# A recurrence without the filler matmuls beside its even blocks

## The chip, the cores and the metric

The kernel runs on the 8 cores of one Trainium2 chip. Each core has a tensor engine (TensorE, PE in the profile, with its weight loads as PEld), VectorE (DVE), ScalarE (ACT), GpSimd (POOL) and SyncE (SP, which issues transfers). The engines run side by side and wait for each other on semaphores. The metric is the device time of the slowest core, in microseconds, as the median of several runs.

## The reference

The program is a small decoder: six sublayers on a batch of 16 sequences of 128 tokens with 128 channels, each followed by a residual addition and a layer norm. The second sublayer is the one that matters here. It is a recurrence over the 128 tokens, for each of the 16 batches b with its own 128 x 128 matrix W:

```
def step(W, x_t):
    pre = jnp.einsum('boi,bi->bo', W, x_t)
    y_t = jax.nn.sigmoid(pre)
    dW = jnp.einsum('bo,bi->boi', y_t, x_t) - (y_t ** 2)[..., None] * W
    W_new = W + lr * dW
    return (W_new, y_t)
```

Here `x_t` is the input at token t, `W` starts as the context of that batch, and `lr` is 1/128. The first sublayer is an attention with 16 heads; the later four are a gated dense layer, two attentions and a mixture of experts.

## The kernel before

All eight cores do the first attention and the recurrence for all 16 batches. After that each core takes only its own two batches. The stages are separated by a barrier of all engines: `part_ends()` (lines 76 to 79) clears the semaphores and calls `nc.all_engine_barrier()`, and the call at line 1773 stands behind the recurrence.

The recurrence never forms W. It keeps y and the running products of the factors (1 - lr y^2), the coefficients `CF`, and works in 16 blocks of 8 tokens. Every engine has a function `slot(k, j)`, called for k = 0 to 15 with j = k % 2, so that its instructions stand in the order in which it runs them.

Within a block the 8 steps are a chain of small operations. DVE makes the input of the sigmoid (`PN`, a scan at L1023), ScalarE the sigmoid (L950), its square (L955) and a copy (L956), DVE and GpSimd update the rows of the later steps, and DVE applies the decay to the coefficients (`decay`, L1015). The last decay of a block raises `fin_ready` for the last time in that block.

At a block's boundary PE comes in. It waits for `fin_ready` and `cy_ready`, transposes the coefficients (L859), ScalarE copies the result (L945), and PE makes the near products of the next block from it (L863 and L864). DVE has meanwhile multiplied the prepared inputs with the last coefficients (`t0`, L996, which waits for `rp_ready` in an even block and for `rpb_ready` in an odd one) and adds both (L1005), which gives the first sigmoid of the block its input.

The rest of PE's work prepares later blocks:
- in an even block (j = 0) it transposes U (L869), makes one product for the following odd block (L878), then the gram products of the next blocks (L833);
- in an odd block, after the near products, it starts the accumulation for the next pair of blocks with two products (L840 and L841), adds the far products, one call for each batch (L904, each two instructions in the trace), with the transpose of U among them, and closes with L908, which raises `rp_ready` for the next even block. Blocks 1 and 15 have no far products.

`keep_clock` (L137 to L139) issues products of a tile of zeros with itself into a bank that nobody reads until it is written again; these are the fillers. In the recurrence they are issued by `beside_steps(k, steps)`: for each step s it waits for the y of that step and issues 8 fillers of 128 columns. Even blocks from 2 to 14 call it for steps 4 to 7, at the end of PE's work, and block 15 calls it for all eight steps. Ahead of them PE waits once for `rest_ready`, since the fillers write the bank of the near products `np1`, which DVE reads at L1046.

The next stage starts on PE with transposes of Y for two groups of four batches (`outputs`, L1216), 12 wide fillers of 512 columns, and the transposes of the third group.

Of the kernel before, what the change touches and what calls it, by code (L numbers as in the profile page):

```python
# [16 lines left out]
B, S, D = 16, 128, 128  # L17
# [21 lines left out]
C = 8  # L39
# [14 lines left out]
def need(eng, sem, value):  # L54

    if value <= 0:
        return
    eng.wait_ge(sem, value)


def decoder_program(nc, a, out):
    with ExitStack() as ctx:
# [74 lines left out]
        def keep_clock(bank_ap, times, columns=4 * P):  # L137
            for _ in range(times):
                nc.tensor.matmul(bank_ap, still[:, 0:P], still[:, 0:columns], start=True, stop=True)  # L139
# [405 lines left out]
        def recurrence(XTt, YT, more_loads):  # L545
# [22 lines left out]
            RESTS = C - 2  # L568
            with ExitStack() as scope:
# [20 lines left out]
                with ExitStack() as inner:  # L590
# [10 lines left out]
                    @block.sync  # L601
                    def _(sp):
                        sp.dma_start(same[:], a["same"]).then_inc(c_loaded, 16)
                        for dst, name in more_loads:
                            sp.dma_start(dst[:], a[name]).then_inc(moe_landed, 16)
                        sp.wait_ge(c_loaded, 16)

                        sp.wait_ge(far_gram_kept, quads)
                        for k in range(1, NBLK):
                            sp.dma_start(gstore[k], GF[C * k:C * k + C, C * k:C * k + C, :]).then_inc(g_stored[k > GFIRST], 16)  # L610
# [121 lines left out]
                def lps(what, shape):  # L732
                    return scope.enter_context(nc.psum_tensor(f"rec_{what}", shape, F32))
# [15 lines left out]
                np1, utp = lps("np1", [P, D]), lps("utp", [P, D])  # L749
# [7 lines left out]
                def blocks(eng, slot):  # L757
                    for k in range(NBLK):
                        slot(k, k % 2)
# [67 lines left out]
                @block.tensor  # L827
                def _(pe):
                    def grams(k, j):
                        need(pe, gram_kept, k - 1)  # L830
                        if k == 1:
                            pe.wait_ge(gb_kept, 1)
                        nc.tensor.matmul(gp[j][:, 0:3 - j, :], XTt[:, C * k:C * k + C, :].rearrange("p t b -> p (t b)"),  # L833
                                         XTt[:, C * k + C:C * k + (4 - j) * C, :], start=True, stop=True).then_inc(gram_ready, 1)

                    pe.wait_ge(prod_ready, 1)
                    nc.tensor.matmul(gbp, lrs[:], prod[:], start=True, stop=True).then_inc(gb_ready, 1)

                    def w0x(t):
                        nc.tensor.matmul(rp[:], identR[:], W0X[0][:, :, t], start=True, stop=False, skip_group_check=True)  # L840
                        return nc.tensor.matmul(rp[:], identR[:], W0X[1][:, :, t], start=False, stop=False, skip_group_check=True)  # L841

                    w0x(slice(0, 2 * C)).then_inc(rpb_ready, 1)
                    grams(0, 0)

                    def beside_steps(k, steps):
                        for s in steps:

                            pe.wait_ge(y_ready, C * k + s + 1)
                            keep_clock(np1[:], 8, D)  # L850

                    def slot(k, j):
                        first_pair = k < 2
                        after_a_block = not (first_pair and k == 0)
                        if after_a_block:

                            pe.wait_ge(fin_ready, C * k)
                            pe.wait_ge(cy_ready, C * k)
                            nc.tensor.transpose(ctp, coefs(1 - j, slice(1, 1 + C)).rearrange("p s b -> p (s b)"),  # L859
                                                ident[:]).then_inc(ct_ready, 1)  # L860
                            pe.wait_ge(masked_ready, k)
                            pe.wait_ge(ct_kept, k)
                            nc.tensor.matmul(np0, cTk[:, 1 - j, :], gm[1 - j][:, 0, 0:3 * B], start=True, stop=True).then_inc(near_ready, 1)  # L863
                            nc.tensor.matmul(np_rest, cTk[:, 1 - j, :], gm[1 - j][:, 0, 3 * B:], start=True, stop=True).then_inc(near_ready, 1)  # L864
                        def transpose_u():

                            pe.wait_ge(u_ready, k)
                            need(pe, ut_kept, k - 1)
                            nc.tensor.transpose(utp[:], U[:].rearrange("p s b -> p (s b)"), ident[:]).then_inc(ut_ready, 1)  # L869

                        if j == 0:
                            if after_a_block:
                                transpose_u()
                            if after_a_block:

                                pe.wait_ge(t0_ready, k)
                                pe.wait_ge(ut_kept, k)
                                nc.tensor.matmul(rp[:, :, C:2 * C], uTk[:, 1, :], gm[1][:, 1, :].rearrange("p (t b) -> p b t", b=B),  # L878
                                                 start=False, stop=True, skip_group_check=True).then_inc(rpb_ready, 1)
                            grams(k + 1, 1)  # L880
                            if k < NBLK - 2:
                                grams(k + 2, 0)
                            if after_a_block:

                                pe.wait_ge(rest_ready, RESTS * k + 1)
                                beside_steps(k, range(4, C))
                            return
                        if k == NBLK - 1:

                            pe.wait_ge(rest_ready, RESTS * k + 1)  # L890
                            beside_steps(k, range(0, C))
                            return
                        if first_pair:
                            transpose_u()

                        pe.wait_ge(t0_ready, k)
                        ins = w0x(bass.ds(C * k + C, 2 * C))
                        if not first_pair:
                            for half_ in ut_landed:
                                pe.wait_ge(half_, 8 * (k - 1))  # L900
                            for b in range(B):
                                if b == 2:
                                    transpose_u()
                                ins = nc.tensor.matmul(rp[:, b, :], UT[:, b, :], GF[:, C * k + C:C * k + 3 * C, b],  # L904
                                                       start=False, stop=False, skip_group_check=True)
                        ins.then_inc(far_ready, 1)
                        pe.wait_ge(ut_kept, k)
                        nc.tensor.matmul(rp[:], uTk[:, 0, :], gm[0][:, 1:3, :].rearrange("p h (t b) -> p b (h t)", b=B),  # L908
                                         start=False, stop=True, skip_group_check=True).then_inc(rp_ready, 1)

                    blocks(pe, slot)

                @block.scalar
# [938 lines left out]
```

## Time and profile before

| | us |
|---|---|
| median of 3 runs (lowest, highest) | 537.1 (536.45, 537.74) |
| time of the profiled execution | 538.94 |
| its span on the slowest core (core 2) | 537.1 |
| spans of the cores 0 to 7 | 532.8, 536.3, 537.1, 535.3, 530.8, 535.6, 532.4, 533.9 |
| busy on core 2: PE, PEld, DVE, ACT, POOL | 450.2, 350.0, 392.9, 384.1, 170.4 |

The span goes from the first to the last instruction of a core; the time of an execution also holds what lies around it. A busy share is an average over stages with different limits: PE's includes the fillers. The recurrence lies between about 260 and 401 us on core 2. The granted clock (PEclk) is the share of TensorE's full speed that its throttle grants; it takes two levels, 0.50 (1.2 GHz) and 1.00 (2.4 GHz), and a value between them in a row is a stretch in which it changed.

### The profile page before, as it was taken

The page shows a single profiled execution, that of the slowest core. Times are in us where ns is not written, and L with a number is a line of the kernel's source. Part 1 is how long each engine was busy: PE and PEld are TensorE (multiplying, and loading weights), DVE is VectorE, ACT ScalarE, POOL GpSimd, SP SyncE. Part 2 cuts the span into 40 slices and gives each one's busy share as a digit, 9 for nine tenths or more (in the row PEclk, how much of TensorE's full clock was granted, in tenths as well). Part 3 has the DMA queues.
Part 4 walks back from the last instruction along what each step waited for, and adds up shares of the span by engine and source line. Part 5 has one row for each costly group of instructions (what it writes and reads, how often), then busy time and mean ns, then how long its engine had stood idle before and what let it go on. Part 6 is the DMA issues. An engine that isn't in the chain of part 4 may idle for free. (4 is left out here: it accounts for less than half of the span.)

```text
span 537.1 us, 10272 instructions; the slowest of 8 cores (530.8 to 537.1 us)
## 1 busy us (share of the span) xinstructions
PE 450.2 (84%) x2459; PEld 350.0 (65%) x2459; DVE 392.9 (73%) x1950; ACT 384.1 (72%) x1392; POOL 170.4 (32%) x260
## 2 busy tenths in 40 slices
PE   4989999999999999986338777786678399798995
PEld 2767888888888888756126655675474247375894
DVE  1699888999999989756378787787858765353764
ACT  2599999999999999942266666666654649392762
POOL 0135334433443333423233434433313229000000
PEclk7899999999999999997657667776659769897998
DMA  8670000000000000024301231214000000000000
GB/s 182 211 239 0 2 1 2 1 2 0 2 0 2 0 2 0 2 82 179 122 6 51 86 89 50 84 46 129 2 1 1 1 0 2 0 2 1 0 1 11
DMA packets 9380, 21.43 MB, mean 40 GB/s; under 512 B 2508, under 2 KB 5384, under 8 KB 8808
## 3 DMA queue, kind: packets, MB, share of 16 engines
q1 hardware_dynamic: 9176, 20.25, 12.5%
q10 hardware_dynamic: 144, 0.52, 0.3%
q8 instruction: 20, 0.33, 0.3%
q14 instruction: 40, 0.33, 0.2%
HBM read 19.79 MB, written 0.19 MB: 37 GB/s over the span
## 5 line engine op out<-in xcount | busy, mean ns | idle before, releaser
L245 POOL TENSOR_TENSOR a_P<-a_P,a_rl 128x512 f32<-128x512 f32 x64 | 66.7, 1042 | 123.7 <-DVE a_rl L495 123.7
L404 ACT ACTIVATE a_P<-a_E,a_least 128x128 f32<-128x128 f32 x256 | 100.0, 398 | 0.0
L502 DVE CUSTOM_DVE_ANT_0 a_E<-a_sp,causal 128x128 f32<-128x128 f32 x256 | 57.9, 282 | 0.5 <-PE a_sp L146 0.5
L950 ACT ACTIVATE rec_YC<-rec_PN 128x32 f32<-128x32 f32 x128 | 29.8, 233 | 35.0 <-DVE rec_PN L1023 17.5
L454 DVE TENSOR_TENSOR a_ZL<-a_zp,a_ZH 128x512 fp32r<-128x512 f32 x57 | 39.5, 692 | 17.9 <-ACT a_ZH L390 16.0
L404 ACT ACTIVATION_READ_ACCUMULATOR a_P<-a_E,a_least 128x1 f32 x256 | 49.8, 194 | 0.0
L789 POOL TENSOR_TENSOR rec_gt<-rec_GW,rec_YC 128x80 f32<-128x80 f32 (+2 forms) x90 | 31.5, 350 | 53.3 <-ACT rec_YC L950 51.5
L521 DVE TENSOR_TENSOR a_PTL<-a_tp,a_PTH 128x512 fp32r<-128x512 f32 x64 | 43.6, 681 | 3.2 <-ACT a_PTH L430 3.0
L533 DVE TENSOR_TENSOR a_OL<-a_op,a_OH 128x512 fp32r<-128x512 f32 x64 | 43.5, 680 | 1.0 <-ACT a_OH L436 1.0
L436 ACT CAST a_OH<-a_op 128x512 fp32r<-128x512 f32 x64 | 37.9, 592 | 5.9 <-PE a_op L146 3.0
L339 PE MATMUL a_tp<-ident,a_P 128*128 128x128 f32 x256 | 38.4, 272 | 0.7 <-POOL a_P L245 0.7
L430 ACT CAST a_PTH<-a_tp 128x512 fp32r<-128x512 f32 x64 | 37.9, 593 | 0.4 <-PE a_tp L339 0.3
L339 PEld LDWEIGHTS a_tp<-ident,a_P 128*128 128x128 f32 x256 | 31.7, 141 | 9.3 <-POOL a_P L245 1.5
L1015 DVE SCALAR_TENSOR_TENSOR rec_CF<-rec_sq,rec_CF 128x16 f32<-128x16 f32 (+7 forms) x128 | 31.2, 244 | 7.2 <-ACT rec_sq L955 7.1
L390 ACT CAST a_ZH<-a_zp 128x512 fp32r<-128x512 f32 x57 | 33.6, 589 | 2.2 <-PE a_zp L146 2.1
L1023 DVE TENSOR_TENSOR_SCAN rec_PN<-rec_YC,rec_W 128x64 f32<-128x64 f32 x112 | 31.3, 280 | 3.7 <-ACT rec_YC L950 1.8
L955 ACT ACTIVATE rec_sq<-rec_YC 128x16 f32<-128x16 f32 x128 | 29.4, 230 | 4.2
L139 PEld LDWEIGHTS rec_np<-still 128*128 128x128 bf16 x288 | 27.3, 135 | 7.8 <-DVE rec_W L1065 5.8
L144 PE MATMUL a_op<-a_PTH,a_XSH 128*128 128x512 f32 x64 | 30.8, 481 | 0.7 <-DVE a_PTL L521 0.6
L139 PE MATMUL rec_np<-still 128*128 128x128 bf16 x288 | 28.1, 287 | 1.8 <-DVE rec_W L1046 1.0
L1159 POOL TENSOR_TENSOR rstd<-rstd,half 128x4 f32<-128x4 f32 (+1 forms) x8 | 7.1, 890 | 67.2 <-DVE rstd L1616 56.1
L144 PE MATMUL a_zp<-a_XH,a_MH 128*128 128x512 f32 x57 | 22.7, 398 | 4.6 <-DVE a_ML L448 3.8
(335 smaller groups left out, 1325.9 us busy)
## 6 DMA issues: line engine op xcount, KB each, us to landing
rec_GW<-gstore SPq DMA_DIRECT2D x15, 512.0 KB, 3.8
DWT<-in_dwT SPq DMA_DIRECT2D x1, 1664.0 KB, 9.7
GP<-in_gpT SPq DMA_DIRECT2D x1, 1664.0 KB, 9.7
UP<-in_upT SPq DMA_DIRECT2D x1, 1664.0 KB, 13.2
CTXT<-in_ctxT SPq DMA_DIRECT2D x1, 1024.0 KB, 8.6
XT<-in_xT SPq DMA_DIRECT2D x1, 768.0 KB, 9.6
rec_UT<-rec_uTk SPq DMA_DIRECT2D x12, 64.0 KB
CTXT<-in_wk ACTq DMA_DIRECT2D x1, 512.0 KB, 6.5
```

The costliest lines, as they stand in the source:

```text
L139: nc.tensor.matmul(bank_ap, still[:, 0:P], still[:, 0:columns], start=True, stop=True)
L144: nc.tensor.matmul(out_ap, lh, rh, start=start, stop=False)
L245: nc.gpsimd.tensor_tensor(Pb[:, n % 3], Pb[:, n % 3], rl[:, n % 2, :].unsqueeze(2).to_broadcast([P, HU, S]), ALU.mult).then_inc(pn_ready, 1)
L339: ins = nc.tensor.transpose(tp[n % 2][:, h, :], Pb[:, n % 3, h, :], ident[:])
L390: nc.scalar.copy(ZH[:, m // 4 % 2, m % 4], z_bank(m)[:]).then_inc(zh_ready, 1)
L404: ins = nc.scalar.activation(Pb[:, n % 3, h, :], Eb[:, n % 2, h, :], ACT.Exp, scale=-1.0, bias=least[:, n % 2, h:h + 1], accum_out=total[: ...
L430: nc.scalar.copy(PTH[:, n % 2], tp[n % 2][:]).then_inc(pth_ready, 1)
L436: nc.scalar.copy(OH[:, n // 4 % 2, :, n % 4, :], op[n % 2][:]).then_inc(oh_ready, 1)
L454: nc.vector.tensor_tensor(ZL[:, m // 4 % 2, m % 4], z_bank(m)[:], ZH[:, m // 4 % 2, m % 4].bitcast(F32), ALU.subtract).then_inc(zl_ready, 1)
L502: ins = nc.vector.tensor_tensor_reduce(Eb[:, n % 2, h, :], sp[n % 2][:, h, :], nmask[:], 1.0, MOST, ALU.add, ALU.min, accum_out=least[:, n ...
L521: nc.vector.tensor_tensor(PTL[:, n % 2], tp[n % 2][:], PTH[:, n % 2].bitcast(F32), ALU.subtract).then_inc(ptl_ready, 1)
L533: nc.vector.tensor_tensor(OL[:, n // 4 % 2, :, n % 4, :], op[n % 2][:], OH[:, n // 4 % 2, :, n % 4, :].bitcast(F32), ALU.subtract).then_in ...
```

## The change

The function `beside_steps` and its two calls are removed, with the wait for `rest_ready` that stood ahead of each. All else is as it was, the fillers of the other stages too.

```
-                    def beside_steps(k, steps):
-                        for s in steps:
-
-                            pe.wait_ge(y_ready, C * k + s + 1)
-                            keep_clock(np1[:], 8, D)
-
                     def slot(k, j):
                         first_pair = k < 2
                         after_a_block = not (first_pair and k == 0)
...
                             grams(k + 1, 1)
                             if k < NBLK - 2:
                                 grams(k + 2, 0)
-                            if after_a_block:
-
-                                pe.wait_ge(rest_ready, RESTS * k + 1)
-                                beside_steps(k, range(4, C))
                             return
                         if k == NBLK - 1:
-
-                            pe.wait_ge(rest_ready, RESTS * k + 1)
-                            beside_steps(k, range(0, C))
                             return
```

## Rows read from the trace of the kernel before

**Rows 1.** DVE's timeline, core 2: start, us, instruction, last decays and first additions

```profile
322.01 0.29 DVE L1015 SCALAR_TENSOR_TENSOR rec_CF<-rec_sq,rec_CF 128x128 f32<-128x128 f32 x1 [0.44 <-ACT rec_sq L955]
...
323.71 0.19 DVE L1005 TENSOR_TENSOR rec_PN<-rec_ctp,rec_t 128x16 f32<-128x16 f32 x1 [0.93 <-PE rec_ctp L863]
...
330.25 0.29 DVE L1015 SCALAR_TENSOR_TENSOR rec_CF<-rec_sq,rec_CF 128x128 f32<-128x128 f32 x1 [0.44 <-ACT rec_sq L955]
...
332.26 0.19 DVE L1005 TENSOR_TENSOR rec_PN<-rec_ctp,rec_t 128x16 f32<-128x16 f32 x1 [1.23 <-PE rec_ctp L863]
```

**Rows 2.** Windows, core 2: stretch, busy PE, PEld, DVE, ACT, POOL, PEclk, DMA

```profile
339.00:340.00 1.00, 0.81 (x14) 0.62 (x11) 0.72 (x3) 0.58 (x4) 0.65 (x1) 1.00 0.00 0
...
346.00:347.00 1.00, 0.00 (x0) 0.00 (x0) 0.83 (x5) 0.82 (x5) 0.00 (x0) 0.50 0.32 94
```

**Rows 3.** PE's timeline, core 2, odd block 7 and even block 8

```profile
324.48 3.20 PE L904 MATMUL rec_rp<-rec_GF,rec_UT 128*128 128x16 f32 x28
327.53 1.09 PE L908 MATMUL rec_rp<-rec_gm,rec_uTk 128*128 128x256 f32 x2
330.60 0.47 PE L859 MATMUL rec_ctp<-ident,rec_CF 128*128 128x128 f32 x1 [1.98 <-DVE rec_CF L1015]
331.52 0.63 PE L863 MATMUL rec_ctp<-rec_gm,rec_cTk 128*128 128x48 f32 x2 [0.45 <-ACT rec_cTk L945]
331.95 0.68 PE L864 MATMUL rec_np<-rec_gm,rec_cTk 128*128 128x80 f32 x2
...
336.67 3.03 PE L139 MATMUL rec_np<-still 128*128 128x128 bf16 x32
```

**Rows 4.** PE's groups by line, core 2, 262 to 402 us: the far products

```profile
L904 PE MATMUL rec_rp<-rec_GF,rec_UT 128*128 128x16 f32 x192 | 22.2, 258 | 0.0
```

**Rows 5.** PE's timeline, core 2, block 1

```profile
272.16 0.68 PE L864 MATMUL rec_np<-rec_gm,rec_cTk 128*128 128x80 f32 x2
...
273.07 0.41 PE L841 MATMUL rec_rp<-rec_W0XL,rec_identR 128*128 128x256 f32 x1
```

**Rows 6.** Timeline of PE's weight loads, core 5, block 5

```profile
307.34 2.68 PEld L904 LDWEIGHTS rec_rp<-rec_GF,rec_UT 128*128 128x128 f32 x12
```

**Rows 7.** PE's timeline, core 5, block 5

```profile
305.57 4.99 PE L904 MATMUL rec_rp<-rec_GF,rec_UT 128*128 128x16 f32 x28
310.40 1.20 PE L908 MATMUL rec_rp<-rec_gm,rec_uTk 128*128 128x256 f32 x2
```

**Rows 8.** Timeline of all engines, core 2, block 15 and the next stage

```profile
390.42 0.29 DVE L1015 SCALAR_TENSOR_TENSOR rec_CF<-rec_sq,rec_CF 128x128 f32<-128x128 f32 x1 [0.44 <-ACT rec_sq L955]
...
393.05 0.18 DVE L1005 TENSOR_TENSOR rec_PN<-rec_ctp,rec_t 128x16 f32<-128x16 f32 x1 [2.01 <-PE rec_ctp L863]
...
394.38 6.58 PE L139 MATMUL rec_np<-still 128*128 128x128 bf16 x64 [0.98 <-DVE rec_W L1046]
...
399.55 0.41 ACT L930 COPY YT<-rec_YC 128x128 f32<-128x128 f32 x1
...
402.47 1.14 PE L1216 MATMUL own_bank<-ident,YT 128*128 128x128 f32 x8 [1.51 <-PEq L79]
...
403.45 2.75 PE L139 MATMUL own_bank<-still 128*128 128x512 bf16 x12
...
406.04 0.61 PE L1216 MATMUL own_bank<-ident,YT 128*128 128x128 f32 x4
...
408.02 0.68 DVE L1519 TENSOR_TENSOR RES<-own_bank,X 128x512 f32<-128x512 f32 x1
```

**Rows 9.** Windows, core 5, block 5, the first and last of eight

```profile
306.00:306.50 0.50, 0.50 (x7) 0.50 (x6) 0.47 (x5) 0.38 (x3) 0.31 (x1) 1.00 0.11 33
...
309.50:310.00 0.50, 0.50 (x4) 0.50 (x4) 0.50 (x5) 0.40 (x3) 0.28 (x1) 0.50 0.00 0
```

**Rows 10.** PE's timeline and a window, core 2, the start of the recurrence

```profile
260.06 1.83 PE L837 MATMUL rec_gp<-rec_prod,rec_lrs 128*128 128x448 f32 x2 [7.25 <-PEq L590]
...
263.00:264.00 1.00, 1.00 (x3) 0.42 (x2) 0.56 (x5) 0.94 (x5) 0.00 (x0) 0.59 0.92 217
```

## The prediction, made before the changed kernel had run

> **What bounds the kernel now.** I read the spans of the cores first: core 2 is the slowest (537.1 us) and every core has the recurrence, so a change there moves all eight alike. Next came the slices of the page (the granted clock lies between 0.5 and 0.9 in the recurrence, about 260 to 401 us), then PE's groups in that stretch, then the timelines of VectorE (DVE) and PE over one pair of blocks, and last the granted clock beside them, on core 2 and on the other cores.
>
> The recurrence is 16 blocks of 8 steps, and its path is a chain of short DVE and ScalarE operations. The pair of block 7 and block 8 shows it. The last decay of block 6 ends at 322.01 + 0.29 = 322.30, that of block 7 at 330.25 + 0.29 = 330.54 [rows 1]: an odd block lasts 8.24 us. I call such an end F. PE is on the path only at the boundary: transpose of the coefficients, copy by ScalarE, near product, first addition (L1005). From F to that addition it is 323.71 - 322.30 = 1.41 us into block 7 and 332.26 - 330.54 = 1.72 us into block 8 [rows 1]. The difference is the clock: at the next boundary into an odd block (block 9, 339 to 340) it is granted at 1.00 (2.4 GHz), at the end of that block (346 to 347) at 0.50 (1.2 GHz) [rows 2]. So PE goes into an even block at the low clock, comes up while the fillers run at the end of it (336.67 to 339.70 [rows 3]), and falls back as the odd block ends.
>
> The second thing to see is how much PE does in an odd block. There are 192 far products at L904, 32 in each of the six blocks 3, 5, 7, 9, 11 and 13 [rows 4]. They take 3.20 us for 28, that is 0.114 us each, and the product that closes the group, L908, ends at 327.53 + 1.09 = 328.62 [rows 3]. That is F + 6.32, so PE is ready 1.92 us before the block ends, and waits. This margin is what the change spends.
>
> **The change part by part.** It takes out 32 fillers in each of the even blocks 2 to 14 (7 x 32 = 224) and 64 in block 15, with their waits. No result depends on them. Nothing is added.
>
> *Six odd blocks (3 to 13).* Without fillers PE's work in an even block ends with the gram products at about 336.7, where the fillers start now [rows 3], and it is idle until F at about 339.3. I take it that the clock is then still at 0.50 at the boundary and stays there. For that pace I add up PE's own queue from F:
> - to the end of the near products: block 8 is such a boundary, L864 ends at 331.95 + 0.68 = 332.63, F + 2.09 [rows 3];
> - the two products with W0X: in block 1, at the low clock, three products of that sort (L869, L840, L841) fill the time from the end of L864 (272.84) to the end of L841 (273.48), 0.21 each [rows 5]. Two make 0.43: F + 2.52;
> - 32 far products. Core 2 has none at the low clock, but core 5 has: in its block 5 the clock falls while they run, and 12 weight loads then take 2.68 us, 0.223 each [rows 6]. 32 x 0.223 = 7.14, and the transpose among them 0.21: F + 9.87;
> - L908: on core 5 from the end of the far products (305.57 + 4.99 = 310.56) to 310.40 + 1.20 = 311.60, 1.04 us [rows 7]: F + 10.91.
>
> The transpose of the next boundary (L859) stands behind L908 in PE's queue and so ends about 0.21 after it, at F + 11.12. At an undisturbed boundary it ends 330.60 + 0.47 - 330.54 = 0.53 after its own F [rows 3]. The chain therefore goes on as if the block had ended at F + 10.59, instead of F + 8.24: 2.35 us more. The slower boundary by itself (1.72 - 1.41 = 0.31) is inside this, as DVE's own chain would be done at F + 8.55. Six blocks: 6 x 2.35 = **+14.1 us**. Lower end of a block 1.9 (some far products still at the high clock, the next weight load taken ahead of L908's end), upper end 2.6 (everything waits for L908's semaphore).
>
> *Block 15, start.* This boundary is at the low clock already, and the fillers of block 14 stand in the way of its transpose: from F (390.42 + 0.29 = 390.71) to the addition (393.05) it is 2.34 us [rows 8], against 1.72 at the boundary into block 8. **-0.6 us.**
>
> *Block 15, end.* The next stage begins behind a barrier of all engines. The 64 fillers end at 394.38 + 6.58 = 400.96, ScalarE's last copy at 399.55 + 0.41 = 399.96 [rows 8]. **-1.0 us.**
>
> *Start of the next stage.* The fillers of block 15 leave PE at the high clock for it. Without them PE starts at the low one: the eight transposes there (1.14 us) and the 12 wide fillers behind them (2.75) slow down, at most to twice, so that the third group of transposes (it ends at 406.04 + 0.61 = 406.65) slips by up to 3.9 us. DVE takes that group at 408.02, 1.37 later [rows 8]. The cost lies between 0 and 2.5 us; as the clock comes back while those fillers run, I take **+1.1 us**.
>
> The sum is 14.1 - 0.6 - 1.0 + 1.1 = +13.6 us. The profiled execution had a span of 537.1 us and a time of 538.94; 538.94 + 13.6 = 552.5 for such an execution. The median of the runs without profile is 537.1, 1.84 lower, and the same sum on it gives **550.7 us**. With six blocks at 1.9 to 2.6 (11.4 to 15.6) and the three end terms at -1.6 to +0.9 the likeliest case spans 546.9 to 553.6.
>
> One rule speaks against this. On core 5 the clock is granted at 1.00 in 306.0 to 306.5 and at 0.50 in 309.5 to 310.0, and PE is busy in the whole of both and of all the time between, with far products and nothing else [rows 9]. So these products neither held the clock there nor brought it back. The Trainium skill, page "TensorE: Matmul & The Clock Gate", section "Why this matters for your kernels", says that a TensorE which is kept busy without a break gets to its full clock; by that rule the odd block would heal itself, which is rival A below. The trace of core 5 disagrees with the rule for this kind of product.
>
> **The rivals.**
> *A: the far products bring the clock back.* The burst at the stage's start shows a rise: PE is busy from 260.06 on, and the clock leaves 0.50 within 263 to 264 [rows 10]. If it rose as long after the near products of an odd block begin (331.52, F + 0.98 [rows 3]), that would be at about F + 4.6, after some 9 of the 32. The other 23 at 0.114 end at about F + 7.2, L908 at F + 8.2, ahead of DVE's F + 8.55. Only the boundary is dearer: 6 x 0.31 = 1.9, with the end terms (-0.5) +1.4: 538.5 us. For it: the burst. Against it: rows 9. Chance 0.08.
>
> *B, the other side: the products ahead of the fillers raise the clock alone.* Then the odd blocks stay as they are and the fillers were only in the way: -0.6 - 1.0, about 0.1 at each of six boundaries, and the next stage at 0 to +1.1: 534.9 to 536.0, say 535.5 us. It decides at the boundary into block 3: is the clock at 1.00 at L859 without fillers. For it: in the burst such products did raise it. Against it: the burst was unbroken; in an even block these products run for under 3 us with PE idle before and after. And in block 14 even products with fillers did not raise it: the transpose into block 15 is slow. Chance 0.06.
>
> *C: mixed.* The rise in an even block depends on how the products fall, so that two to four of the six odd blocks could start at the high clock and run half of their far products there. Three blocks saved: 550.7 - 3 x 2.35 = 543.6 us. Against it: the time is that of the slowest of eight cores, so luck on one core gains nothing. Chance 0.08.
>
> **How the numbers follow.** The forecast has a chance of 0.78, A 0.08, B 0.06, C 0.08. A difference of about 0.2% (1.1 us) is what a measurement of this kernel can tell from none. Faster is B: 0.06. Within 0.2% (536.0 to 538.2) is the lower edge of A and the upper of B: 0.05. Slower: 0.89. The range for 8 in 10 takes the forecast's own span with 0.4 above it and reaches down to include most of C: 543.5 to 554.0.
>
> **What would show it.** Right: the L904 rows at about 0.22 us each in all six blocks, PE's clock 0.50 from block 2 to block 15 on every core, L908 without idle time before the next L859, the waits of DVE's t0 (L996) on L908, odd blocks of about 10.6 us and even ones as before (8.7), the barrier some 1 us nearer to the last ScalarE copy, the next stage opening at 0.50. Wrong: a clock of 1.00 at L859 of an odd block (B or C), or one that rises while L904 runs (A); or odd blocks that stay below 9 us at the low clock, which would mean that PE's margin was larger than the 1.92 us that I read.

## The result and the profile after

The changed kernel takes 547.91 us (median of 4 runs, 546.37 to 548.37) against 537.34 us for the kernel before on the same chip: the medians differ by 10.6 us. The ratio on record is 1.0182 (95% interval 1.0159 to 1.0204), which is a little less, +9.8 us on 537.34. The forecast was 550.7 us, +13.6, with a range of 543.5 to 554.0: slower for the reason given, but by about a quarter less. The profiled execution of after took 548.37 us, with a span of 546.6 on core 7.

The change shifts the numbering. L859, L863 and L864 (transpose and near products) are now L853, L857 and L858; L904 and L908 (far products and the product that closes their group) are L891 and L895; on DVE L996, L1005 and L1015 (t0, first addition, decay) are L983, L992 and L1002.

Table 1 cuts the span at the same places in both traces. F is, as in the prediction, the end of a block's last decay.

| stretch, us | core 2 before | after | core 7 before | after |
|---|---|---|---|---|
| F of block 2 to F of block 14 (six pairs) | 102.67 | 111.50 | 102.77 | 111.52 |
| block 15 | 9.20 | 8.62 | 9.20 | 8.60 |
| F of block 15 to the next stage's first transposes | 2.56 | 1.57 | 2.54 | 1.57 |
| from there to the first products of the dense layer | 15.57 | 16.26 | 15.58 | 17.12 |
| from there to the end | 119.1 | 119.2 | 119.1 | 119.2 |
| sum of the differences | | +8.0 | | +8.8 |

The mean of the eight spans goes from 534.3 to 542.9, +8.7. The slowest core differs between the two executions (core 2, then core 7), since the recurrence does not begin at the same time everywhere: the F of block 0 lies at 270.75 and 268.27 on core 2 (before, after) and at 267.39 and 271.28 on core 7.

Now one pair of blocks, block 3 and the start of block 4. DVE's timeline of after on core 2 (start, us, instruction, in brackets the idle time ahead of it and its releaser) answers to [rows 1]:

```profile
285.29 0.29 DVE L1002 SCALAR_TENSOR_TENSOR rec_CF<-rec_sq,rec_CF 128x128 f32<-128x128 f32 x1 [0.44 <-ACT rec_sq L942]
285.62 0.29 DVE L983 TENSOR_TENSOR rec_t<-rec_rp,rec_CF 128x128 f32<-128x128 f32 x1
...
287.30 0.19 DVE L992 TENSOR_TENSOR rec_PN<-rec_ctp,rec_t 128x16 f32<-128x16 f32 x1 [1.23 <-PE rec_ctp L857]
...
293.87 0.29 DVE L1002 SCALAR_TENSOR_TENSOR rec_CF<-rec_sq,rec_CF 128x128 f32<-128x128 f32 x1 [0.44 <-ACT rec_sq L942]
296.08 0.29 DVE L983 TENSOR_TENSOR rec_t<-rec_rp,rec_CF 128x128 f32<-128x128 f32 x1 [1.92 <-PE rec_rp L895]
...
297.37 0.19 DVE L992 TENSOR_TENSOR rec_PN<-rec_ctp,rec_t 128x16 f32<-128x16 f32 x1 [0.84 <-PE rec_ctp L857]
```

Into odd block 3 it is 287.30 - 285.58 = 1.72 us from F to the first addition. Block 3 itself runs to 294.16, 8.58 us. Then DVE stops: L983 waits 1.92 us for L895, and into even block 4 it is 297.37 - 294.16 = 3.21 us, where [rows 1] had 1.72. Over the recurrence this new wait is the third line below (waits of core 7, 262 to 410 us: total, times, longest); the second is the wait for the near products at all boundaries, the first a wait of GpSimd.

```profile
POOL rec_gm L771 <- PE rec_rp L895: 21.5, 6, 3.7
DVE rec_PN L992 <- PE rec_ctp L857: 16.0, 15, 1.4
DVE rec_t L983 <- PE rec_rp L895: 10.8, 6, 1.9
```

Six waits, one for each odd block with far products, 10.8 us in all. GpSimd waits for the same product; in this pair it is off the path, since the near product of block 4 (the last line below) waits for ScalarE's copy and not for GpSimd. PE's timeline of the same stretch on core 2 says what PE was doing; it answers to [rows 3]:

```profile
285.64 0.47 PE L853 MATMUL rec_ctp<-ident,rec_CF 128*128 128x128 f32 x1 [2.29 <-DVE rec_CF L1002]
286.56 0.63 PE L857 MATMUL rec_ctp<-rec_gm,rec_cTk 128*128 128x48 f32 x2 [0.45 <-ACT rec_cTk L932]
287.00 0.68 PE L858 MATMUL rec_np<-rec_gm,rec_cTk 128*128 128x80 f32 x2
...
287.77 0.41 PE L841 MATMUL rec_rp<-rec_W0XL,rec_identR 128*128 128x256 f32 x1
287.98 0.87 PE L891 MATMUL rec_rp<-rec_GF,rec_UT 128*128 128x16 f32 x4
...
288.94 5.99 PE L891 MATMUL rec_rp<-rec_GF,rec_UT 128*128 128x16 f32 x28
294.77 1.20 PE L895 MATMUL rec_rp<-rec_gm,rec_uTk 128*128 128x256 f32 x2
295.78 0.40 PE L853 MATMUL rec_ctp<-ident,rec_CF 128*128 128x128 f32 x1
296.63 0.63 PE L857 MATMUL rec_ctp<-rec_gm,rec_cTk 128*128 128x48 f32 x2 [0.45 <-ACT rec_cTk L932]
```

PE idles 2.29 us before the boundary (the fillers stood there), and from 285.64 on it never catches up: the 28 far products take 5.99 us instead of the 3.20 of [rows 3], and the next L853 stands right behind L895, with no bracket, although its coefficients were ready at 294.16. The groups of PE and of its weight loads (255 to 420 us, core 7: busy us, mean ns) say that this is so in all six blocks: one far product lasts 365 ns on average, against 258 in [rows 4]:

```profile
L891 PE MATMUL rec_rp<-rec_GF,rec_UT 128*128 128x16 f32 x192 | 41.2, 365 | 0.0
...
L891 PEld LDWEIGHTS rec_rp<-rec_GF,rec_UT 128*128 128x128 f32 x192 | 42.3, 334 | 0.0
```

The clock, in the windows of core 7 (columns as in [rows 2]; the far products run from 309.90 to 315.89):

```profile
309.00:310.00 1.00, 1.00 (x8) 1.00 (x7) 0.97 (x8) 0.65 (x4) 0.65 (x2) 0.50 0.00 0
...
315.00:316.00 1.00, 1.00 (x6) 1.00 (x6) 0.12 (x1) 0.38 (x2) 0.00 (x0) 0.50 0.00 0
```

PE and its weight loads are busy for the whole of each microsecond from 309 to 316, and the granted clock stays at 0.50 (1.2 GHz). DVE, in contrast, is nearly idle at the end: it waits.

### The profile page after: what moved, and what is told of

Read it like the earlier page. It is cut to its first block and busy times, and to the rows that moved or that the text cites. A ratio compares the mean times of both kernels' runs of the same rounds, so it can differ in the third digit from the quotient of the medians.

```text
span 546.6 us, 9688 instructions; the slowest of 8 cores (539.5 to 546.6 us)
## 1 busy us (share of the span) xinstructions
PE 452.1 (83%) x2171; PEld 349.2 (64%) x2171; DVE 393.3 (72%) x1950; ACT 384.6 (70%) x1392; POOL 170.2 (31%) x260
## 5 line engine op out<-in xcount | busy, mean ns | idle before, releaser
L891 PEld LDWEIGHTS rec_rp<-rec_GF,rec_UT 128*128 128x128 f32 x192 | 42.3, 334 | 0.0
L891 PE MATMUL rec_rp<-rec_GF,rec_UT 128*128 128x16 f32 x192 | 41.2, 365 | 0.0
L1002 DVE SCALAR_TENSOR_TENSOR rec_CF<-rec_sq,rec_CF 128x16 f32<-128x16 f32 (+7 forms) x128 | 31.3, 245 | 7.1 <-ACT rec_sq L942 7.0
L771 POOL TENSOR_TENSOR rec_gm<-rec_graw,rec_same 128x384 f32<-128x384 f32 (+1 forms) x15 | 13.0, 869 | 53.8 <-ACT rec_graw L912 32.2
L853 PE MATMUL rec_ctp<-ident,rec_CF 128*128 128x128 f32 x15 | 6.5, 434 | 26.9 <-DVE rec_CF L1002 26.9
```

## The experiments

Theory T: without the fillers PE goes into the odd blocks at the low clock, the far products at L904 then take nearly twice as long, and PE's queue, not the slow boundary, delays the next even block. Rival R1: the low clock at the boundary (transpose and near products) is the cost. Rival R2: part of the time has another source (DVE or ScalarE slower, the next stage, the barrier). All ratios are against the kernel before on the same chip. The spans of stretches come from one profiled execution of each kernel.

### The two calls apart

Only block 15's fillers taken out:

```
-                            pe.wait_ge(rest_ready, RESTS * k + 1)
-                            beside_steps(k, range(0, C))
```

> Fillers back beside the even blocks 2 to 14, none in block 15. Theory (the far products of the odd blocks at the low clock overrun PE's margin; six pairs of blocks are 8.8 us longer in the trace of the changed kernel): the far products run at 0.114 us each again, the pairs are as before, and what is left of the change is block 15: the barrier 1.0 us earlier, the next stage 0.7 to 1.6 us slower. Together -0.3 to +0.6 us against the kernel before, 537.0 to 537.9, ratio 1.000. Rival 1 (most of the loss is the low clock that block 15 hands to the next stage): 3 us or more of the loss stay, 540 or above.

Measured: ratio 1.0008 (0.9994 to 1.0022). The six pairs are back (102.8 us on core 2, where the change had 111.5). F of block 15 to the next stage went from 2.56 to 1.57 us, and the next stage to the dense layer from 15.57 to 16.97 on core 2. The gain of 1.0 is real, and the next stage, 1.4 us longer without the fillers ahead of it, gives it back.

Only the even blocks' fillers taken out:

```
-                            if after_a_block:
-                                pe.wait_ge(rest_ready, RESTS * k + 1)
-                                beside_steps(k, range(4, C))
```

> Fillers in block 15 alone, none beside the even blocks. Theory: the six pairs cost 8.8 us as in the changed kernel, the start of block 15 gains 0.6 (no fillers of block 14 ahead of the transpose), end of the recurrence and next stage as in the kernel before: +8.2 us, about 545.5, far products at 0.21 us each. Rival 1 (block 15 carries most of it): +3 or less, 540 or below.

Measured: ratio 1.0191 (1.0165 to 1.0218), about 2 us more than expected. The six pairs took 110.3 to 111.6 us, as in the change, so its loss in the recurrence lies in this part. The profiled execution has a further loss elsewhere: on cores 1, 3 and 7 the stretch from the dense layer to the end takes 121.6 us instead of 119.2. Windows of core 7 in this kernel, a stretch with little for PE to do:

```profile
466.00:467.00 1.00, 0.54 (x3) 0.30 (x2) 0.07 (x1) 0.27 (x1) 0.00 (x0) 1.00 0.00 0
467.00:468.00 1.00, 0.41 (x1) 0.18 (x1) 0.51 (x3) 0.00 (x0) 0.00 (x0) 0.59 0.00 0
...
480.00:481.00 1.00, 1.00 (x6) 1.00 (x5) 0.84 (x7) 0.70 (x3) 0.00 (x0) 0.59 0.00 0
```

The clock falls within 467 to 468 and comes back only within 480 to 481, in the last attention. The last experiments return to this.

### Half of the far products, at the low clock

In the changed kernel, the far products of every second batch are left out, so that its results lack those contributions:

```
-                            for b in range(B):
+                            for b in range(0, B, 2):
```

> The changed kernel (no fillers) with the far products of every second batch left out, so the contributions of the far blocks are missing for eight batches. Theory: 16 products less at 0.209 are 3.3 us less in PE's queue, L908 ends at about 7.2 us after the last decay, before the block's end at 8.6; the boundary into even blocks is back at 1.72 us, a pair at 17.1, and the time is 0.5 us under the kernel before (-1.5 to +0.5): 536 to 538, although the clock is low at every boundary. Rival 2 (what costs is the low clock at the boundaries and in the small products there): the time stays within 2 us of the changed kernel, 546 to 548.

Measured: ratio 1.0011 (0.9996 to 1.0025), +0.6 us; a pair with the low clock at its odd boundary takes 17.1 to 17.5 us. PE's timeline of core 2, block 3:

```profile
287.83 3.01 PE L891 MATMUL rec_rp<-rec_GF,rec_UT 128*128 128x16 f32 x14
290.67 1.20 PE L895 MATMUL rec_rp<-rec_gm,rec_uTk 128*128 128x256 f32 x2
293.93 0.48 PE L853 MATMUL rec_ctp<-ident,rec_CF 128*128 128x128 f32 x1 [2.05 <-DVE rec_CF L1002]
```

14 products take 3.01 where 28 took 5.99, so the pace is still the low one; but PE is done early and waits 2.05 us for DVE, as it did before the change. The addition into even blocks is back at F + 1.72. Rival R1 falls as the main cause: in 37 of the 48 odd blocks (eight cores, six each) the boundary is slow here too, and the time is within 0.3% of before. Its size can be read: on the four cores where all six are slow (1, 3, 4 and 5) the six pairs take 103.7 us, 1.2 more than the mean of before (102.5), where the change takes 8.6 more. What costs beyond that is the length of PE's queue at the low clock.

### More work on PE in the odd blocks, with and without the fillers

Eight more products of zeros ahead of the closing product, once in the changed kernel and once in the kernel before:

```
+                        if not first_pair:
+                            keep_clock(utp[:], 8, D)
```

> The changed kernel with 8 products of zeros put into each of the six odd blocks ahead of L908. Theory: PE's queue is the path there, and what is added to it (8 x 0.107 us, 0.86 per block) comes out one for one: +5.1 us against the changed kernel, about 553. Rival 3 (something other than PE is late at the boundary into even blocks, a transfer or GpSimd, and PE only looks busy): +0 to +1, about 548.

> The kernel before, with its fillers, and the same 8 products of zeros ahead of L908 in each of the six odd blocks. Theory: at the high clock PE has about 2 us of margin in an odd block, 8 products more (0.45 to 0.86 us) fit into it, and the time stays as before: 537.3, within 1 us. Rival 3 (such products cost by themselves, wherever PE stands): +3 us or more, as the changed kernel lost 3.5 us by them.

Measured: in the changed kernel 1.0248 (1.0222 to 1.0274), 3.5 us over the change itself; in the kernel before 1.002 (0.9991 to 1.0049). PE's timeline of core 2, first the changed kernel with the eight products, block 5:

```profile
305.39 5.99 PE L891 MATMUL rec_rp<-rec_GF,rec_UT 128*128 128x16 f32 x28
311.22 1.01 PE L139 MATMUL rec_utp<-still 128*128 128x128 bf16 x8
312.03 1.17 PE L897 MATMUL rec_rp<-rec_gm,rec_uTk 128*128 128x256 f32 x2
313.01 0.40 PE L853 MATMUL rec_ctp<-ident,rec_CF 128*128 128x128 f32 x1
```

then the kernel before with them, block 7:

```profile
318.30 3.20 PE L904 MATMUL rec_rp<-rec_GF,rec_UT 128*128 128x16 f32 x28
321.34 0.61 PE L139 MATMUL rec_utp<-still 128*128 128x128 bf16 x8
...
324.44 0.48 PE L859 MATMUL rec_ctp<-ident,rec_CF 128*128 128x128 f32 x1 [1.59 <-DVE rec_CF L1017]
```

In the first, L897 starts 0.81 after the first of the eight products (312.03 - 311.22), the next transpose has no idle time ahead of it, and a pair at the low clock grows from 18.6 to 19.4: paid in full. In the second the wait for DVE shrinks from 1.98 [rows 3] to 1.59 and the pairs stay as they were. A pair grew by 0.78 us and not by the 0.86 expected, which makes 4.7 for six. In the mean of the eight cores the six pairs go from 111.1 to 115.3, +4.2; in some pairs of both kernels the clock was up at the odd boundary (14 and 17 of 48). Why the ratio moved by 3.5 only is not shown.

### Half of the fillers

In the kernel before, even blocks issue them beside steps 6 and 7 only (16 instead of 32):

```
-                                beside_steps(k, range(4, C))
+                                beside_steps(k, range(6, C))
```

> The kernel before with fillers beside the steps 6 and 7 of even blocks only, 16 in place of 32; block 15 unchanged. Theory (the fillers act through the clock alone): PE is idle for about 1 us ahead of them, the clock comes up before the far products in few blocks only, and each odd block has its far products either at 0.114 or at 0.21 us, hardly between; +6 to +9 us, 543 to 546.5. Rival 4 (each filler gives its share): half of the loss, +4 to +5, and a pace between the two in all six blocks.

Measured: 1.0149 (1.0132 to 1.0167), +8.0 us, where no fillers cost 9.8; half of the fillers keep less than a fifth of the gain. PE's timeline of core 2, blocks 2 and 3, then 4 and 5:

```profile
283.82 1.23 PE L139 MATMUL rec_np<-still 128*128 128x128 bf16 x16 [1.02 <-ACT rec_YC L950]
...
287.12 3.31 PE L904 MATMUL rec_rp<-rec_GF,rec_UT 128*128 128x16 f32 x28
...
300.56 1.87 PE L139 MATMUL rec_np<-still 128*128 128x128 bf16 x16 [1.03 <-ACT rec_YC L950]
...
305.46 6.00 PE L904 MATMUL rec_rp<-rec_GF,rec_UT 128*128 128x16 f32 x28
```

The same 16 fillers run at the high clock in one even block (1.23 us) and at the low one in the next (1.87), and the far products behind them run at one pace or the other, 3.31 or 6.00. Over the eight cores, four of the 48 odd blocks have 3.2 to 3.3 us and all others 6.0, none a pace between. A high clock at the boundary is not enough: in 20 of the 48 the transpose took 0.33 us, but only in those four did the clock last through the far products. Where it stayed low, the fillers also stand in the way: the first addition of the odd block comes at F + 2.06 instead of 1.72.

### Trimming the fillers that stand in the way

The fillers of block 14 and of the last steps delay a transpose (the 0.6 and 1.0 us of the forecast). The first kernel below leaves out those of block 14, of step 7 of block 15 and of step 7 of blocks 2 to 12, the second all of these but the last:

```
-                            if after_a_block:
+                            if after_a_block and k < NBLK - 2:
...
-                                beside_steps(k, range(4, C))
+                                beside_steps(k, range(4, C - 1))
...
-                            beside_steps(k, range(0, C))
+                            beside_steps(k, range(0, C - 1))
```

> The kernel before with fewer fillers: none in block 14, in block 15 for steps 0 to 6, in the blocks 2 to 12 for steps 4 to 6 (24 in place of 32). Theory: the transpose into block 15 is 0.6 us earlier, the barrier 0.8 earlier, and the transposes into odd blocks no longer stand behind fillers (up to 1.2 us over six blocks) while PE is still busy up to the block's end, so that the clock comes up as before: -2.4 us, 534.9 (-0.6 to -3.0). Rival 5 (24 fillers are too few, some blocks miss the high clock): +1.6 us for each pair that misses it, no gain or a loss.

> The kernel before without the fillers of block 14 and without those of the last step of block 15; the blocks 2 to 12 keep their 32. Theory: 0.6 us at the transpose into block 15 and 0.8 us at the barrier, with at most 0.3 back if the next stage starts at the low clock on some cores: -1.3 us, 536.0, ratio 0.9976. If the clock of the next stage needs all 64 fillers, its 1.4 us at the low clock come back and the time is as before.

Measured: 0.9977 (0.9964 to 0.999) and 1.0001 (0.998 to 1.0022), 1.2 and 1.4 us worse than expected. In the recurrence the gain is there (first kernel: six pairs 101.4 to 102.4 us, in the mean 101.8 against 102.5 before; block 15 8.61; its end to the next stage 1.57 to 2.07). It is lost again after the dense layer, as in the second experiment: that stretch takes 121.5 to 121.6 us on cores 2 to 5 of the first kernel and 121.5 to 121.8 on cores 0, 1, 3 and 6 of the second, instead of 119.1. The third and fourth kernel add two wide fillers in the pauses ahead of the last attention, to the first trim and to the kernel before:

```
+                        if l is norms[1]:
+                            keep_clock(bank[0][:], 1)
...
+                        if i == 1:
+                            keep_clock(bank[0][:], 1)
```

> The trimmed fillers of e7, and two wide fillers more at the start of the last attention, one in each of the two pauses in which PE waits for ScalarE (0.46 and 0.66 us). In the trace of e7 four of the eight cores need 121.5 us from the products with ffw to the end where the others need 119.3, and on those the clock is low at the start of that attention for 12 us. Theory: what e7 gains in the recurrence (2.5 to 3 us) is half lost there, because the clock's fall now lands in that pause; with the pauses filled the clock comes back earlier there, these cores return to about 119.5, and the slowest core gains 1 to 2 us over e7: 534.7 to 535.7 with the kernel before at 537.3, ratio 0.993 to 0.996. Rival (the 121.5 has another cause, or the pauses are too short to matter): as e7, 0.998.

> The kernel before with nothing changed but those two wide fillers. Theory: in the kernel before every core of the profiled execution needs 119.1 us for that part, the clock being up there, so the fillers find nothing to mend and fit into the pauses: 537.3, ratio 1.000 (0.999 to 1.002). If the pauses cost the kernel before as well, it gains as much as e9 gains over e7.

Measured: 0.9957 (0.9944 to 0.9971) and 1.0013 (0.9998 to 1.0028). Windows and PE's timeline of core 4, where the clock fell at the same place in both executions, 41.5 us after the first product of the dense layer; first with the trim alone:

```profile
455.00:456.00 1.00, 0.48 (x1) 0.18 (x1) 0.42 (x3) 0.00 (x0) 0.00 (x0) 0.50 0.00 0
...
468.00:469.00 1.00, 1.00 (x6) 0.85 (x5) 0.91 (x8) 0.77 (x4) 0.00 (x0) 0.70 0.00 0
...
456.93 2.77 PE L139 MATMUL own_bank<-still 128*128 128x512 bf16 x6
...
462.56 5.49 PE L1300 MATMUL own_bank<-own_KX,own_QU 128*128 128x512 f32 x6 [0.66 <-ACT own_QU L1438]
```

and with the two fillers (the two L139 x1):

```profile
454.00:455.00 1.00, 0.65 (x2) 0.35 (x3) 0.00 (x0) 0.27 (x1) 0.00 (x0) 0.50 0.00 0
...
460.00:461.00 1.00, 0.56 (x3) 0.15 (x2) 0.00 (x0) 0.77 (x2) 0.00 (x0) 0.98 0.00 0
...
455.25 2.77 PE L139 MATMUL own_bank<-still 128*128 128x512 bf16 x6
...
458.33 0.63 PE L139 MATMUL own_bank<-still 128*128 128x512 bf16 x1
...
460.01 0.40 PE L139 MATMUL own_bank<-still 128*128 128x512 bf16 x1
460.85 1.98 PE L1304 MATMUL own_bank<-own_KX,own_QU 128*128 128x512 f32 x4 [0.44 <-ACT own_QU L1442]
463.20 1.10 PE L1304 MATMUL own_bank<-own_KX,own_QU 128*128 128x512 f32 x2 [0.37 <-DVE own_least L1658]
```

In both, the six older fillers take 2.77 us, at the low clock. With the trim alone the clock comes back within 468 to 469, some 11 us after they began, and six products of the attention take 5.49 us; with the two fillers it is back within 460 to 461, some 5 us after, and the same six are done at 464.30, 3.45 after the first began. The stretch to the end takes 118.3 us on this core instead of 121.6, and 117.3 to 120.1 on all. Part of that is not the two fillers' doing as far as the traces show: on cores 1, 3 and 7 (117.3 to 117.7) the clock does not fall there at all, and on core 3 it was still up 4 us ahead of the first of the two, where with the trim alone it had fallen.

The version with both is 0.4% faster than the kernel before. The last run says that the two fillers alone bring nothing: the stretch stays at 119.1 to 119.2. The intervals of the trim with and without the two fillers overlap a little, and the two were not run side by side; that the fillers won part of the difference rests on the traces of that stretch.

## Why the prediction was right, and where it was off

**Clock at the boundary: right, with exceptions.** Block 3 above goes in with 1.72 us instead of the 1.41 of [rows 1]. In 14 of the 48 odd blocks, on every core at least once, the transpose took 0.33 instead of 0.47 us: the clock was up there without any filler, which is the condition of rival C. PE's timeline and windows of core 7:

```profile
288.63 0.33 PE L853 MATMUL rec_ctp<-ident,rec_CF 128*128 128x128 f32 x1 [2.27 <-DVE rec_CF L1002]
...
291.28 5.99 PE L891 MATMUL rec_rp<-rec_GF,rec_UT 128*128 128x16 f32 x28
...
287.00:288.00 1.00, 0.00 (x0) 0.00 (x0) 0.81 (x5) 0.83 (x5) 0.00 (x0) 1.00 0.12 45
...
290.00:290.50 0.50, 0.50 (x5) 0.50 (x4) 0.37 (x4) 0.34 (x2) 0.00 (x0) 0.50 0.00 0
```

The clock is at 1.00 while PE is idle ahead of the boundary and at 0.50 by 290.00, before the 28 far products begin; these take 5.99 us, as in all 48 blocks. Such a pair saves 0.2 to 0.95 us (17.97 here, 18.63 on cores with the low clock), not the 2.35 that rival C counted. What brings the clock up in those pairs was not tried.

**Length of PE's queue: right in kind, over-sized in one term.** From F on core 2, block 3, forecast against measured: near products F + 2.09 and F + 2.10; the two products with W0X F + 2.52 and F + 2.60; far products F + 9.87 and F + 9.35; closing product F + 10.91 and F + 10.39; next transpose F + 11.12 and F + 10.60. The term that missed most is the far products, forecast at 32 x 0.223 + 0.21 = 7.35 us and measured at 6.75. The 0.223 was 2.68 us divided by 12 weight loads [rows 6]. But twelve loads in a queue span eleven paces and the whole of the last one; with the 334 ns of one load above it is (2.68 - 0.33) / 11 = 0.214, and the 28 products of after give (5.99 - 0.365) / 27 = 0.208. 32 x 0.208 is 0.5 us less than 7.14 in each block, 3 us of the sum.

**Length of an odd block before: taken from the shortest.** The cost of a block was counted against the 8.24 us of block 7. On core 2 the six odd blocks of before last 8.44, 8.47, 8.24, 8.32, 8.71 and 8.73 us, mean 8.49; block 7 is the shortest. Its boundary is 1.41 us and the others' up to 1.67, and blocks 11 and 13 are 0.2 to 0.3 longer apart from their boundaries. That is 0.25 in each block, 1.5 us of the sum. With both terms mended a block costs 10.60 - 0.53 - 8.49 = 1.58 us and six cost 9.5; core 2's one pair with the clock up takes 0.7 less, which gives the +8.8 of the table. That is 1.47 for a block, below the 1.9 that the prediction set as the lower end.

**Where the time shows: not where the prediction looked.** It expected odd blocks of about 10.6 us with even ones as before, and took odd blocks below 9 us at the low clock as a sign that PE's margin was larger than 1.92. From F to F, odd blocks (3 to 13) last 8.2 to 8.9 us over all cores and the even ones behind them 9.4 to 10.3. The margin was spent all the same, as L983's wait for L895 shows. But that wait begins only after the last decay of the odd block, so it counts into the even one; the sign was ill-chosen.

**Ends: right.** Block 15's start -0.6, measured -0.58 and -0.60. Its end -1.0, measured -0.99 and -0.97. The next stage +1.1 within 0 to 2.5, measured +0.69 on core 2 and +1.54 on core 7, where the transposes and the wide fillers stand as follows (PE's timeline, core 7; [rows 8] has 1.14 and 2.75):

```profile
410.27 1.95 PE L1203 MATMUL own_bank<-ident,YT 128*128 128x128 f32 x8 [8.09 <-PEq L79]
412.01 4.85 PE L139 MATMUL own_bank<-still 128*128 128x512 bf16 x12
```

**Rivals.** A (the far products bring the clock back) falls: in the block shown above the clock is 0.50 while PE is busy 1.00, and the 28 products take 5.99 or 6.00 us in all 48 blocks. By the Trainium skill, page "TensorE: Matmul & The Clock Gate", section "Why this matters for your kernels", a TensorE that is kept busy warms up. For these products of 16 columns with a weight load each the trace shows otherwise, and the measurement decides. B (the products ahead of the fillers raise the clock alone) falls with the sign of the result and with the half of the fillers that lost most of the gain. C was half seen, as told above.

**What stays open.** The pairs and ends give +8.0 to +8.8 on a core, the ratio +9.8 and the medians +10.6. The sum in the trace would put the time at 545.3 to 546.1 us, just under the likeliest case of 546.9 to 553.6; that the measured time lies inside it is in part luck. The rest is smaller than the spread in the end of block 0 (261.7 to 271.8 us over the cores and traces of all kernels), which none of these edits touches; I did not follow it further. That the stretch after the dense layer can cost 2.4 us more, by where the clock falls in it, was not in the prediction; the change itself did not meet it in its trace (119.1 to 119.3 on all cores).

## What to carry to other kernels

Filler products pay where dense work behind them has less slack than the low clock takes from it: here 28 of the 32 far products alone needed 2.8 us more, and PE had 1.92 to spare. Check the fillers by the pace of that later work, not by their own length or by the clock at one point, and trim those that stand ahead of a waiting product; then look at the next stages, since a moved fall of the clock can take the gain back. When a pace is read from a group, take the last instruction's length out of the span, and count a block against the mean of its kind, not against the one that was looked at first.

## What the runs showed of the hardware

- The far products (16 columns, a weight load each) come one every 0.109 us at a granted clock of 1.00, (3.20 - 0.258) / 27, and every 0.208 at 0.50, (5.99 - 0.365) / 27: nearly in proportion. DVE's own chain was no slower: block 3 on core 2 lasts 8.58 us with a boundary of 1.72, and lasted 8.44 with one of 1.60.
- Sixteen fillers of 128 columns left the clock up through the far products in 4 of 48 odd blocks and not in the others, by the same instructions (on core 2, 1.23 and 1.87 us for the sixteen).
- Late in the kernel, with the same instructions, the clock falls at different places from one core or execution to another, and where it stayed low longest the stretch to the end took 2.4 us more than 119.1. With one wide product in each of two later pauses it came back some 5 us, not 11, after PE's work resumed on core 4.
